# A macaron block on eight cores: three blocks joined into one, and a new order of norms, keys, queries, peaks, weight splits and routing

### What does this kernel compute?

```python
# x: (4, 1024, 128); 16 heads of 64, 4 key/value heads; 8 experts of width 512, the best 2 gated
def ffn(x, Wr, W1, b1, W2, b2):
    probs = softmax(x @ Wr)
    top_v, top_i = top_k(probs, 2)
    cw = sum((top_v / sum(top_v))[:, :, None] * one_hot(top_i, 8), axis=1)
    return sum(cw[:, e:e + 1] * (relu(x @ W1[e] + b1[e]) @ W2[e] + b2[e]) for e in range(8))

def attn(x, Wq, Wk, Wv, Wo):      # causal, scale 64 ** -0.5, a key head for 4 query heads
    q, k, v = heads(x @ Wq.T), repeat(heads(x @ Wk.T), 4), repeat(heads(x @ Wv.T), 4)
    return merge(softmax(q @ k.T * scale + causal) @ v) @ Wo.T

x = x + 0.5 * ffn(layernorm(x), ...)
x = x + attn(layernorm(x), ...)
x = x + 0.5 * ffn(layernorm(x), ...)
```

### What was edited?

All three layers become one block, so no barrier stands between them. Eight PSUM banks are allotted by hand: hidden products, expert sums, scores, values and items take numbered banks, and where a bank passes from one layer to the next the first user waits for its last reader. The SBUF buffers of the layers lie at fixed offsets, one layer's over another's, and the first use in the new layer waits likewise. The last three value steps of attention take turns with the first three hidden products of the second expert layer. The step of each small thing is held in tables. Most stand where they stood, or a step or two away. The notable moves: `weights 1` comes before the third hidden product and before the first logits; two peaks of the second tile come in the last step of the first layer, two more and the filling of ones ahead of the first score, and the other peaks of that tile a step earlier; the splits of the second layer come at steps 3, 8, 13 and 15 instead of 5, 8, 15 and 19; the logits and the routing of its first chunk start two steps earlier.

```diff
+LAYER_H = ((0, 1, 2), (4, 0, 3))
+LAYER_Y = ((3, 4, 5), (5, 1, 2))
+SCORE_BANKS, VALUE_BANKS = (4, 1), (2, 5)
+LAYER_ITEMS, ATTENTION_ITEMS = (6, 7), (6, 7, 0, 3)
+LAST_ITEM = 62
...
+LOGITS = (C0, C0 + 14, STEP_AT + 56, C2 + 19)
+WEIGHTS = ([C0 + 3, C0 + 6, C0 + 10, C0 + 13, C0 + 17, C0 + 20],
+           [C2 + 3, C2 + 8, C2 + 13, C2 + 15])
...
+PEAKS = ([C1 + 20, C1 + 19, C1 + 24, C1 + 23, C1 + 26, C1 + 27, C1 + 27, C1 + 26],
+         [C1 + 31, STEP_AT + 2, BREAK, C1 + 31, STEP_AT + 2, STEP_AT + 1, STEP_AT, BREAK, STEP_AT + 4, STEP_AT + 2,
+            STEP_AT + 5, STEP_AT + 4, STEP_AT + 5, STEP_AT + 5, STEP_AT + 5, STEP_AT + 4],
...
     def first_layer(self):
...
         self.do("hidden", 1)
         self.do("lower", 1)
+        self.do("weights", 1)
         self.do("hidden", 2)
-        self.item("logits", 0)
         self.do("lower", 2)
-        self.route(0, range(3))
-        self.do("weights", 1)
...
     def attention(self):
-        self.begin((2, 3, 4, 5))
...
-        for n, h in zip((-1, 3, 0, -1, 3, 2, 1, 0, 5, 3, 6, 5, 6, 6, 6, 5), range(HEADS)):
-            put(n, "item", "peak", 1, (h, 0))
...
+        self.take(BREAK)
+        self.use(ATTENTION_ITEMS)
+        for n in range(len(EARLY), len(STEPS)):
+            if n == LAST_ITEM:
+                self.use(LAYER_ITEMS)
+            self.step(n)
+        for k, n in enumerate(range(len(STEPS) - ATT_LAG, len(STEPS))):
+            self.do("hidden", 2 * HSTEPS + k)
+            self.do("lower", 2 * HSTEPS + k)
             self.do("values", n)
 
     def second_layer(self):
-        self.begin((6, 7))
...
-        for n in range(FFN_LAG[2]):
+        for n in range(ATT_LAG, FFN_LAG[2]):
             self.do("hidden", 2 * HSTEPS + n)
             self.do("lower", 2 * HSTEPS + n)
...
-        for k, n in enumerate((5, 8, 15, 19)):
-            put(n, "weights", EXPERTS + k)
...
         def set_ones(pool, half):
 
+            if half == 1:
+                pool.wait_ge(h_used, 2 * HSTEPS)
+                pool.wait_ge(acc_done, 2 * ADDS)
...
         def pe_hidden(pe, m):
-            if m >= H_BANKS:
+            k = m - 2 * HSTEPS
+            if 0 <= k < H_BANKS:
+
+                at = LAYER_H[1][m % H_BANKS]
+                if at in SCORE_BANKS:
+                    pe.wait_ge(exp_done, len(STEPS) - 1 + SCORE_BANKS.index(at))
+                else:
+                    pe.wait_ge(item_free[at], TURNS[at])
+            elif m >= H_BANKS:
...
-            with ExitStack() as second:
...
-                block = second.enter_context(nc.Block())
...
-        with ExitStack() as third:
...
-            block = third.enter_context(nc.Block())
...
+        with nc.Block() as block:
```

More of the change, by code:

```diff
@@ L59, with over @@
 LOWERED = [sum((k in DVE_LOWER) == (n in DVE_LOWER) for k in range(n + 1)) for n in range(len(STEPS))]
+LAST_HIDDEN = [max(m for m in range(2 * HSTEPS) if m % H_BANKS == k) for k in range(H_BANKS)]
+LAST_SUM = [max(E for E in range(HALVES * EXPERTS) if E % Y_BANKS == k) for k in range(Y_BANKS)]
+C0, C1, STEP_AT, C2, C3 = 0, 100, 200, 300, 400
+CHUNK_AT = (C0, C1, C2, C3)
+BREAK, SECOND = 199, 299
+def over(first, last, count):
+    return [first + k * (last - first + 1) // count for k in range(count)]
@@ L73, in __init__ @@
         self.items, self.order, self.turns = [], [], {}
-        self.blocks = []
+        self.places = {}
+        self.place_all()
         self.first_layer()
@@ L78, in __init__, with use @@
         self.at = {(x.kind, x.a, x.b): x for x in self.items}
-    def begin(self, banks):
-        self.order, self.banks, self.count = [], banks, 0
-        self.blocks.append(self.order)
+    def use(self, banks):
+        self.banks, self.count = banks, 0
     def do(self, *what):
@@ L93, in item, with place, take, chunk @@
         self.do("item", x)
[L95 to L103, removed]
+    def place(self, at, *what):
+        self.places.setdefault(at, []).append(what)
+    def take(self, at):
+        for what in self.places.get(at, ()):
+            if what[0] == "item":
+                self.item(*what[1:])
+            else:
+                self.do(*what)
+    def chunk(self, c, following=False):
         for n in range(HSTEPS):
@@ L109, in chunk @@
                 self.do("lower", s + FFN_LAG[c])
[L110 to L114, removed]
+            self.take(CHUNK_AT[c] + n)
+            for k in range(len(EARLY)):
+                if EARLY[k] == CHUNK_AT[c] + n:
+                    self.step(k)
             self.do("second", s)
@@ L121, in chunk, with step @@
                     self.do("add", c, e)
+    def step(self, n):
+        self.do("scores", n)
+        self.take(STEP_AT + n)
+        if n >= ATT_LAG:
+            self.do("values", n - ATT_LAG)
     def gated_at(self, c, e):
@@ L127, in first_layer @@
     def first_layer(self):
[L128 to L131, removed]
+        self.use(LAYER_ITEMS)
+        for stage in range(4):
+            self.do("norm", 0, stage)
         self.do("first_weights", 0)
-        self.do(*last)
+        self.do("norm", 0, 4)
         self.do("weights", 0)
@@ L155, in first_layer @@
[L155 to L177, removed]
-    def attention(self):
-        self.begin((2, 3, 4, 5))
[L181 to L197, removed]
-        for n, h in zip((-1, 3, 0, -1, 3, 2, 1, 0, 5, 3, 6, 5, 6, 6, 6, 5), range(HEADS)):
-            put(n, "item", "peak", 1, (h, 0))
[L200 to L235, removed]
@@ L254, in second_layer @@
-        for k, n in enumerate((5, 8, 15, 19)):
-            put(n, "weights", EXPERTS + k)
[L256 to L264, removed]
+        self.take(SECOND)
+        self.chunk(2, following=True)
+        self.chunk(3)
         self.item("sumT", 3)
@@ L266, in second_layer, with place_all, together, spread @@
         self.item("lastT", 3)
-class Phase:
+    def place_all(self):
+        def together(at, what):
+            for when, x in zip(at, what):
+                self.place(when, *x)
+        def spread(first, last, what):
+            for k, x in enumerate(what):
+                self.place(first + k * (last - first + 1) // len(what), *x)
+        def norm(k):
+            return [("norm", k, stage) for stage in range(5)]
+        def route(c):
+            return [("route", c, stage) for stage in range(ROUTE_STEPS)]
+        def peaks(i, heads, parts=(0,)):
+            return [("item", "peak", i, (h, part)) for h in heads for part in parts]
+        self.place(LOGITS[0], "item", "logits", 0)
+        together(ROUTES[0], route(0))
+        together(WEIGHTS[0], [("weights", e) for e in range(2, EXPERTS)])
+        self.place(OWN, "own_weights")
+        self.place(ONES, "ones", 1)
+        for i in range(SLOTS_Q):
+            together(FINISH[i], [("item", kind, i) for kind in ("sums", "spreadT", "spreadT2", "out")])
+        for c in range(2 * HALVES - 1):
+            together(SUMS[c], [("item", "sumT", c), ("item", "lastT", c)])
+        for k in range(1, 6):
+            together(NORMS[k], norm(k))
+        together(PEAKS[0], peaks(0, range(0, HEADS, 2)))
+        together(PEAKS[1], peaks(1, range(HEADS)))
+        together(PEAKS[2], [x for h in range(0, HEADS, 2) for x in peaks(2, (h, h + 1)) + peaks(2, (h,), (1,))])
+        together(PEAKS[3], peaks(3, range(HEADS), range(2)))
+        for k in range(1, 6):
+            self.place(XT[k], "item", "xT", k)
+        for half in range(HALVES):
+            for g in range(KV_HEADS):
+                self.place(KEYS[half][g], "item", "K", half, g)
+                self.place(QUERIES[half][g], "item", "Q", half, g)
+        for i in range(SLOTS_Q):
+            self.place(MAXIMA[i], "item", "maxT", i)
+        for half in range(HALVES):
+            together(VALUES[half], [("item", "V", half, j) for j in range(2)])
+        together(WEIGHTS[1], [("weights", EXPERTS + k) for k in range(EXPERTS - KEPT)])
+        for c in range(1, 2 * HALVES):
+            self.place(LOGITS[c], "item", "logits", c)
+            together(ROUTES[c], route(c))
@@ L279, in macaron_kernel @@
     kept = ExitStack()
-    now = Phase()
+    now = Memory()
     def buffers(stack):
@@ L361, in macaron_kernel @@
         raw = sb("raw", [P, 2 * RAW * FF])
+        bank = [kept.enter_context(nc.psum_tensor(f"ps{n}", [P, CHUNK], F32)) for n in range(8)]
         now.w1_raw = raw[:, 0:RAW * FF].rearrange("p (r f) -> p r f", r=RAW)
@@ L444, in own_heads @@
         def own_heads(x, side):
-            rows = now.bank[x.bank][side * HEAD:(side + 1) * HEAD, :]
+            rows = bank[x.bank][side * HEAD:(side + 1) * HEAD, :]
             return rows.rearrange("e (h s t) -> e h s t", h=QPK // 2, t=P)
@@ L896, in pool_follow @@
                     pool.wait_ge(w2_upper, x[0] + 1)
-                    w = now.w[expert(x[0])]
+                    w = now.w[x[0] // EXPERTS][expert(x[0])]
                     nc.gpsimd.tensor_tensor(w[3][:], w2_raw(x[0]), w[2][:].bitcast(F32),
@@ L1084, in pe_values @@
             u = i * KV_HEADS + g
```

(117 more changed lines are left out.)

409 lines of the change are left out of this document (176 added, 233 removed).

### What does the profiler show before the change?

One profiled execution on the slowest core, in us unless ns is written; L12 is line 12 of the kernel. 1 busy time (PEld: TensorE's weight loads), 2 busy tenths in 40 slices (PEclk: granted clock), 3 DMA queues, 4 the chain that ended last, 5 costly groups with the idle time before them and its releaser, 6 DMA issues. The chain is left out here.

```text
span 326.8 us, 5088 instructions; the slowest of 8 cores (321.6 to 326.8 us)
## 1 busy us (share of the span) xinstructions
PE 302.1 (92%) x1638; PEld 238.1 (73%) x1638; DVE 242.1 (74%) x594; ACT 195.6 (60%) x404; POOL 145.1 (44%) x140
## 2 busy tenths in 40 slices
PE   6979998999899998789999999989999989979995
PEld 4657885788678866466687777656776669969994
DVE  3778899869788796997888887705467247987674
ACT  1625564363767323579658867799779846534551
POOL 2416567370211114604447865787656622531022
PEclk9779899999999999999799999999999999998999
DMA  5992820720203400103000300000000410000600
GB/s 122 274 291 66 216 65 11 228 69 2 67 1 99 95 0 12 53 3 65 3 0 0 67 1 2 0 2 2 0 1 2 96 36 3 0 2 4 146 0 19
DMA packets 14843, 17.36 MB, mean 53 GB/s; under 512 B 2080, under 2 KB 11488, under 8 KB 14560
## 3 DMA queue, kind: packets, MB, share of 16 engines
q1 hardware_dynamic: 13680, 16.58, 19.5%
q10 hardware_dynamic: 1136, 0.44, 0.7%
HBM read 14.56 MB, written 0.33 MB: 46 GB/s over the span
## 5 line engine op out<-in xcount | busy, mean ns | idle before, releaser
L533 ACT ACTIVATE h_hi_f<-ps_hf 128x512 fp32r<-128x512 f32 (+1 forms) x128 | 62.5, 491 | 75.9 <-PE ps_hf L921 75.7
L465 POOL TENSOR_TENSOR probs_lo<-probs,probs_hi 128x512 fp32r<-128x512 f32 (+1 forms) x69 | 80.6, 1179 | 51.9 <-ACT probs_hi L545 28.7
L797 DVE SCALAR_TENSOR_TENSOR h_lo_f<-ps_hf,h_hi_f 128x512 fp32r<-128x512 f32 (+1 forms) x128 | 69.9, 553 | 22.0 <-ACT h_hi_f L533 21.5
L544 ACT ACTIVATE probs<-ps_s 128x512 f32<-128x512 f32 x80 | 44.8, 559 | 28.0 <-PE ps_s L1078 14.3
L545 ACT ACTIVATE probs_hi<-ps_s 128x512 fp32r<-128x512 f32 x80 | 44.6, 557 | 0.0
L751 DVE CUSTOM_DVE_ANT_0 ps_i<-ps_i,mask_q 128x512 f32<-128x512 f32 x48 | 33.1, 720 | 4.5 <-PE ps_i L985 4.4
L881 POOL TENSOR_TENSOR acc_f<-acc_f,shared 128x512 f32<-128x512 f32 x10 | 13.2, 1321 | 42.9 <-DVE shared L817 42.9
L1073 PE MATMUL ps_s<-q_both,k_twice 128*128 128x512 f32 x80 | 30.8, 385 | 1.4 <-ACT probs_hi L545 1.3
L1098 PE MATMUL ps_v<-probs_hi,v_hi 128*66 128x512 f32 x80 | 31.6, 395 | 0.0
L1074 PE MATMUL ps_s<-q_max,k_low 65*128 65x512 f32 x80 | 30.1, 376 | 0.0
L1102 PE MATMUL ps_v<-probs_lo,v_hi 128*66 128x512 f32 x80 | 30.1, 376 | 0.0
(11 more groups left out here) (266 smaller groups left out, 733.2 us busy)
## 6 DMA issues: line engine op xcount, KB each, us to landing
gate_all<-gate_rows SPq DMA_DIRECT2D x8, 512.0 KB, 4.5
w_later<-in_w SPq DMA_DIRECT2D x8, 256.0 KB, 7.5
q_max<-q_both SPq DMA_DIRECT2D x4, 512.0 KB, 5.1
gate_all<-gate_rows SPq DMA_DIRECT2D x8, 256.0 KB, 5.3
raw<-in_w SPq DMA_DIRECT2D x7, 256.0 KB, 7.5
w_last_f<-in_w_last SPq DMA_DIRECT2D x7, 256.0 KB, 7.7
raw<-in_wq SPq DMA_DIRECT2D x1, 512.0 KB, 6.6
shared<-in_wo SPq DMA_DIRECT2D x1, 512.0 KB, 3.8
```

What stands on the lines that cost most here:

```text
L465: ops.tensor_tensor(now.probs_lo[:, n % ATT_LAG, some], now.probs[:, n % ATT_LAG, some], now.probs_hi[:, n % ATT_RING, some].bitcast(F32), ...
L533: nc.scalar.activation(now.h_hi[:, ring(m), 0:width], now.ps_h[m % H_BANKS][:, 0:width], ACT.Relu).then_inc(relu_done, 1)
L544: nc.scalar.activation(now.probs[:, n % ATT_LAG, some], now.ps_s[n % 2][:, some], ACT.Exp, scale=SCALE)
L797: nc.vector.scalar_tensor_tensor(out=now.h_lo[:, ring(m), 0:width], in0=now.ps_h[m % H_BANKS][:, 0:width], scalar=0.0, in1=now.h_hi[:, rin ...
```

### How long did it take before?

| | before |
|---|---|
| median of 3 runs | 328.23 us (327.18 to 328.38) |
| profiled execution: device time | 328.55 us |
| its span, slowest core | 326.8 us |
| spans of all cores | 321.6 to 326.8 us |
| TensorE matmul (PE) busy | 302.1 us, 92% |
| VectorE (DVE) busy | 242.1 us, 74% |
| ScalarE (ACT) busy | 195.6 us, 60% |
| GpSimd (POOL) busy | 145.1 us, 44% |

### Did it help?

The kernel now needs 0.57% less time.

| | before | after |
|---|---|---|
| median | 328.10 us (15 runs) | 326.35 us (324.54 to 327.38, 15 runs) |
| ratio to before | 1 | 0.9943, 95% interval 0.9924 to 0.9962 |
| profiled execution: device time | 328.55 us | 326.29 us |
| its span, slowest core | 326.8 us | 324.0 us |

The kernel is 0.6% faster. The forecast was 1.7%, 322.7 us, with a range of 319.8 to 326.0, and the time lies above it.

A forecast was written before the change was run, and what follows sets the result against it. TensorE was taken as the bound, busy 302.1 of 326.8 us. Gains of 2.5, 2.3 and 1.3 us sum to 6.1, less 0.6 for reopening gaps, giving 322.7 us, range 319.8 to 326.0.

The forecast's parts named there:

- The other moves, by a step or two: Rest of the reordered steps: they lie where TensorE already has work, so no gain or loss was counted for them.
- The start: Before expert 1's first product: its weight split moves ahead of the routing, closing TensorE's 2.19 us wait; 2.5 us in all.
- The 0.8 us: At the start, after the gap: about 0.8 us gained from part of the slow stretch, where matmuls start 0.43 us apart.
- gaps that reopen: Further on in the kernel: 0.6 us taken off the gain, since weights and gates must now come earlier.
- The step into attention: First layer into attention: TensorE's barrier wait and later 1.92 us wait for VectorE shrink, together about 2.3 us.
- The barrier's 1.12 us: Step into attention: TensorE's wait at the barrier, counted within the 2.3 us.
- four peaks: Step into attention: four move ahead of the first score into VectorE's idle time, each 0.8 to 0.9 us of VectorE.
- The step out of attention: Attention into second expert layer: three hidden products among the last value products close TensorE's 1.35 us barrier wait; 1.3 us.
- The strongest rival: Layer crossings: shared banks bring gaps back larger and the clock falls, about 331 us; slower by over 0.5% given 0.04.

### Why was the prediction wrong?

The kernel went from 328.10 to 326.35 us, where 322.7 was forecast. The direction was right. The main cause of the shortfall is the new order in the middle of attention: steps 24 to 76 of its 80 take 80.1 us instead of 75.0 (mean of eight cores), and moving the row sums, spreads, output products and routing by one or two steps costs 4.9 of these 5.1 us. With these moves alone undone the stretch took 75.2 us and the kernel 322.43 us. The second cause is expert 2's weight split, which stayed behind the routing. With both undone, the first tile's sums left as the change has them, it took 318.29 us.

**"The other moves, by a step or two, lie where TensorE already has work."** This step failed, and it is the one that decides: it put at nothing what cost 4.9 us. An item moved by a step also moves what TensorE does while another engine is late. At step 27 the 1.1 us sums item comes a step too early and waits 0.82 us for ScalarE's copy of the last sums. At step 53 it comes a step too late: before, at step 52, it filled the time in which ScalarE had extra copies to make, and now TensorE waits 1.01 us there and does the item afterwards. Both readings are of rows; the run undid all these moves together. Soon after such a wait the granted clock falls to the lower of its two levels, 1.2 instead of 2.4 GHz, on some cores. Four kernels had both waits, the changed one and three with other single moves undone: 17 of their 32 cores had a fall behind the first and 12 behind the second. In the four kernels without them, the one before among these, no core of 32 had either. Matmuls of 512 columns then start 0.42 to 0.43 us apart instead of 0.23, and a stretch that cost 0.9 us through the wait alone (14.5 instead of 13.6 us on three cores) cost 2.5 us on the five others (16.1). The time is that of the slowest core, and in the profile the two slowest were the two with both falls. The earlier routing was the smaller part: put back by itself, it gained 0.7 us of a stretch that had lost 1.6, and the kernel took 325.61 us. One move of the kind was good: with the first tile's sums put back too, the stretch ahead of step 24 lost 1.6 us.

The Trainium skill, page "TensorE: Matmul & The Clock Gate", section "HAM oscillation — how this bites in real kernels", says that waits for transfers between groups of matmuls can bring the lower clock back, and that its cost is then paid each time. The waits of its example are of about 3 to 5 us. The traces agree on the fall and not on the size: the granted clock was 0.58 from 184 to 188 us and 0.50 from 228 to 232 us on one core, soon after waits of 0.82 and 1.01 us, and the measurement decides.

**The start, 2.5 us forecast.** The wait for expert 1's lower half went, and the fifth Relu came 2.9 us earlier, near the forecast. The 0.8 us in it for a stretch at the lower clock was read from the slowest core; the other seven had no fall there. And four Relus later all of it was gone: TensorE then waited 2.82 us for expert 2's lower half, whose source had been ready at 20.55 us and which VectorE made only at 23.83, behind the routing. The forecast had 0.6 us for gaps that reopen; this one alone was 2.8 us, and the clock fell behind it on six cores. It was VectorE's queue: with this split one step earlier, the wait was 0.35 to 1.46 us, no clock fell there, and the stretch took 6.7 instead of 9.1 us. Some of it came back: on five cores TensorE then waited 0.6 to 2.3 us for the transfer of the gates, ten microseconds later. TensorE ended 1.6 us earlier on the mean of the cores, but the median of that kernel was only 0.7 us lower, 325.69. In its profile four cores instead of two had the fallen clock at step 52; whether that is the reason in the other executions is not shown.

The Trainium skill, page "Perfetto Trace Analysis", section "Tensor Engine Instruction (MATMUL, LD_WEIGHTS)", says that VectorE and ScalarE work strictly first in, first out. The trace agrees: the split lay ready for 3.3 us while routing steps listed ahead of it ran.

**The step into attention, 2.3 us forecast, 2.8 measured** (58.4 instead of 61.2 us from the last Relu of the first layer to step 24). The size held in the sum, but the shares were wrong. The barrier's 1.12 us was counted as part of it. With the barrier gone and the order as before, nothing was gained (61.4 us): TensorE then waited 0.76 and 2.14 us for VectorE. The forecast also says that four peaks (products whose row maxima VectorE takes) move ahead of the first score; two of them stood ahead of it already and move further up, into the first layer. What gains is the new order, and earlier peaks are not all of it. A move that the forecast put at nothing, the sums, spreads and output products of the first tile a step later, is worth 1.6 us in that order: with them put back the stretch took 60.0 us instead of 58.4. The peaks' own share was not isolated, and some of the gain is the clock: seven of eight cores had a fall in this stretch before, none after, and the core without one gained 1.7 us.

**The step out of attention, 1.3 us forecast, 1.6 measured**, in the change as in the kernel with the old order in one block (20.6 instead of 22.2 us). TensorE's 1.35 us at the barrier went, and the first hidden products stand there without a wait. This step held.

**The second layer, nothing forecast, 2.8 us gained** (13.2 instead of 16.0 us). Its earlier weight splits carry 1.4 us of that: put back alone, they brought the kernel to 328.02 us. The rest was not isolated; about 0.6 us of it is the clock, which before fell there on four cores and after on none.

**The strongest rival**, that shared banks tie the layers together and bring the gaps back at the crossings, is refuted: with the new banks and the old order the kernel took 325.70 us and the middle of attention 74.9 us. At the first crossing the gap did come back as waits for VectorE, but no larger (61.4 against 61.2 us). Barriers removed, with three products moved across the second, is thus as good as the whole change with its 326.35 us.

### What carries over to other kernels?

Where one list orders the work of all engines, an item one step away from its place is no small matter: look, for each item moved, at what its neighbour engines are doing in that step, and whether the item fills a gap or meets a copy that is not yet made. Removing a wait gains its length only if the next need of the same kind is already met; here the next expert's weight stood in the same queue behind the same routing. A barrier's wait is worth its length only where the engine that waits is the one that limits the stretch behind it.

### What did the runs show of the hardware that was not expected?

After a TensorE wait of 0.82 us the granted clock fell on five of eight cores that ran the same instructions, and not on the other three: 16.1 against 14.5 us for the stretch. Behind the wait stands the sums item, 16 products of a single column in 1.1 us; with this item and no wait ahead of it no core had a fall. The item follows closely behind the wait at step 52 too, so the runs do not tell the wait's share from the item's. In the kernel before, the wait ahead of the same item at step 11 was 0.6 us, and the clock fell soon after on three of eight cores. A row of core 0, and a window of it (its length, busy us and instructions of PE, PEld, DVE, ACT and POOL, granted clock, share of the DMA engines, GB/s):

```profile
155.43 1.12 PE L998 MATMUL ps_i<-ident,sums 1*128 1x1 f32 x16 [0.59 <-ACT sums L555]
...
158.00:160.00 2.00, 2.00 (x8) 1.41 (x7) 1.06 (x5) 1.08 (x2) 0.49 (x1) 0.50 0.00 0
```

With the losses of the start and of attention undone, the mean granted clock was 0.989 to 1.000 over the cores, against 0.978 to 0.995 in the changed kernel.

TensorE's end came 7.6 us earlier on the mean of the cores (310.9 against 318.5), the device time 8.1 us (318.29 against 326.35). The interval of that kernel's ratio is 1.2 us to either side, so the two agree.
